# A region's lo halves by a negative copy and an adding transfer, with a new order of steps

### Which function is being tuned?

```python
x = x + ffn(conv(x, cond, weights, biases, mod_w, mod_b))

# ffn, rows n of 1024 channels
logits = y @ gate_w.T + expert_bias
top1 = argmax(logits)
base_out = y @ W_up.T
z = einsum('nh,erh->ner', y, lora_A)
out = base_out + (z[n, top1] @ lora_B[top1].T)
```

### Which lines change?

The lo half of the last region (`r = 2`, the only one in `ADDED`) is no longer made by VectorE. GpSimd waits for the hi half, writes its negative into the lo plane, and then issues a DMA that reads W from HBM again and adds it onto that plane, so lo = -hi + W. This is done once for each half of four chunks. TensorE waits for that transfer instead of `wt_lo[2]`, and the four `ffn_lo(2, ...)` steps leave VectorE's list. Beside this, the order of the steps on ScalarE, VectorE and TensorE is new from the start to the end of their lists; the steps themselves are the same. The diff is cut: of the three long lists the first parts are shown.

```diff
@@ -64,6 +64,8 @@
 
     H_TAB, HS_TAB, Q_TAB, R_TAB, BLOCKS = 0, 4, 6, 10, 16
     THREE = 2
+    ADDED = (2,)
+    NEGATED = [(r, half) for r in ADDED for half in range(2)]
     TAP0 = 10
     EDGES = 2
     MOD_B, CONV_B, E_BIAS, MOD_W = B, B + L, B + 2 * L, B + 2 * L + E
@@ -193,7 +195,8 @@
         htab_hi, htab_lo, qrtab_hi, qrtab_lo = sems("htab_hi htab_lo qrtab_hi qrtab_lo")
         wt_hi = [sem(f"wt_hi{r}") for r in range(3)]
         wt_lo = [sem(f"wt_lo{r}") for r in range(3)]
-        bt_hi, bt_ready = sems("bt_hi bt_ready")
+        bt_hi, bt_ready, wt_neg = sems("bt_hi bt_ready wt_neg")
+        wt_sum = [sem(f"wt_sum{r}{half}") for r, half in NEGATED]
 
         xs_edge_ready, h_raw_ready, h_col_ready = sems("xs_edge_ready h_raw_ready h_col_ready")
         he_psum, ue_psum, ve_psum, ye_psum = sems("he_psum ue_psum ve_psum ye_psum")
@@ -385,6 +388,19 @@
                 pool.wait_ge(v1n_step, 1)
                 nc.gpsimd.tensor_tensor(V1n[:, 1:4, :], V1n[:, 1:4, :], inner, ALU.add).then_inc(v1n_ready, 1)
 
+            def negate_hi(r, half):
+                pool.wait_ge(wt_hi[r], half + 1)
+                c0, c1 = CH // 2 * half, CH // 2 * (half + 1)
+                nc.gpsimd.tensor_scalar(ffn_part(LO, r, c0, c1), ffn_part(HI, r, c0, c1).bitcast(F32), -1.0, None,
+                                        ALU.mult).then_inc(wt_neg, 1)
+
+            def add_raw(r, half):
+
+                pool.wait_ge(wt_neg, NEGATED.index((r, half)) + 1)
+                c0, c1 = CH // 2 * half, CH // 2 * (half + 1)
+                nc.gpsimd.dma_start(ffn_part(LO, r, c0, c1), (ffn_w0, ffn_w1, ffn_w2)[r][:, c0:c1, :].bitcast(F32R),
+                                    accum_op=ALU.add).then_inc(wt_sum[NEGATED.index((r, half))], 16)
+
             def y_table():
                 pool.wait_ge(y_taps_ready, 1)
                 nc.gpsimd.tensor_copy(y_tab[0:C, 1:4, :], y_sum[0:C, 0, 1:4, :])
@@ -411,6 +427,10 @@
             y_columns(0, 0)
             y_columns(0, 1)
             y_columns(1, 0)
+            negate_hi(2, 0)
+            add_raw(2, 0)
+            negate_hi(2, 1)
+            add_raw(2, 1)
             y_columns(1, 1)
             lora_lo()
             y_columns(2, 0)
@@ -568,91 +588,91 @@
...
             h_table0(0)
+            square_weights()
             h_table0(1)
-            square_weights()
             root()
+            edge_taps()
             t_scale0(0)
             t_scale0(1)
-            edge_taps()
             h_from_psum(0, 0)
             split_x(1, 0)
             q_scale0(0)
+            q_scale0(1)
+            scale_t(1, 0)
+            qr_table_hi()
+            h_from_psum(0, 1)
+            scale_t(1, 1)
             h_columns(0, 0)
-            q_scale0(1)
-            qr_table_hi()
-            scale_t(1, 0)
-            scale_t(1, 1)
-            split_x(1, 1)
             r_from_psum(0, 0)
             r_from_psum(0, 1)
             ffn_hi(0, 0)
-            h_from_psum(0, 1)
             q_split(1, 0)
+            q_split(1, 1)
+            h_columns(0, 1)
             ffn_hi(0, 1)
-            q_split(1, 1)
+            y_from_psum(0, 0)
+            ffn_hi(1, 0)
+            scale_t(2, 0)
+            split_x(1, 1)
+            scale_t(2, 1)
+            r_from_psum(1, 0)
+            yt_out(0, 0)
+            r_from_psum(1, 1)
+            y_from_psum(0, 1)
+            split_x(2, 0)
             h_from_psum(1, 0)
-            scale_t(2, 0)
-            h_columns(0, 1)
             h_columns(1, 0)
-            y_from_psum(0, 0)
-            scale_t(2, 1)
-            ffn_hi(1, 0)
-            yt_out(0, 0)
-            r_from_psum(1, 0)
-            y_from_psum(0, 1)
+            yt_out(0, 1)
             h_split(1, 0)
-            r_from_psum(1, 1)
+            q_split(2, 0)
+            h_from_psum(1, 1)
...
@@ -981,128 +1001,124 @@
...
+            y_taps()
+            qr_table_lo()
             scale_t(1, 1)
             r_odd_from_psum(0, 0)
             r_odd_from_psum(0, 1)
+            edge_v_scale()
             r_sums(0, 0)
-            edge_v_scale()
             edge_v_bias()
-            r_sums(0, 1)
+            h_differences(0, 0)
             ffn_lo(0, 0)
-            ffn_lo(0, 2)
-            split_x(1, 1)
             edge_y_scale()
             q_split(1, 0)
             edge_y_bias()
             q_split(1, 1)
+            ffn_lo(0, 2)
             h_differences(0, 1)
+            r_sums(0, 1)
+            y_from_psum(0, 0)
+            ffn_lo(0, 4)
+            ffn_lo(0, 6)
+            r_odd_from_psum(1, 0)
+            split_x(1, 1)
             scale_t(2, 0)
-            y_from_psum(0, 0)
+            yt_out(0, 0)
+            x_differences(2, 0)
+            y_from_psum(0, 1)
+            scale_t(2, 1)
+            r_odd_from_psum(1, 1)
             h_differences(1, 0)
-            r_odd_from_psum(1, 0)
-            r_odd_from_psum(1, 1)
-            yt_out(0, 0)
-            ffn_lo(0, 4)
+            yt_out(0, 1)
             r_sums(1, 0)
-            scale_t(2, 1)
-            y_from_psum(0, 1)
             h_split(1, 0)
+            ffn_lo(1, 0)
+            ffn_lo(1, 2)
+            ffn_lo(1, 4)
             r_split(1, 0)
-            ffn_lo(0, 6)
-            yt_out(0, 1)
-            ffn_lo(1, 0)
+            ffn_lo(1, 6)
+            split_x(2, 0)
+            q_split(2, 0)
+            h_differences(1, 1)
+            y_from_psum(1, 0)
             r_sums(1, 1)
-            x_differences(2, 0)
-            q_split(2, 0)
...
@@ -1311,7 +1327,10 @@
                     c, (w, m) = k // 3, PASS[k % 3]
                     if j == 0 and k % 6 == 0:
                         pe.wait_ge(wt_hi[r], c // (CH // 2) + 1)
-                        pe.wait_ge(wt_lo[r], c // 2 + 1)
+                        if r in ADDED:
+                            pe.wait_ge(wt_sum[NEGATED.index((r, c // (CH // 2)))], 16)
+                        else:
+                            pe.wait_ge(wt_lo[r], c // 2 + 1)
                     mm = pe.matmul(fB[r][:, 0:n], YT[:, j % 2, w, c, :], WT[:, m, c, n0:n0 + n], start=(k == 0), stop=(k == FP - 1))
                 if r == 0 and end == FP:
                     mm.then_inc(z_psum, 1)
@@ -1345,8 +1364,8 @@
             make_q0()
             edge_u()
             make_r0()
+            edge_v()
             conv_h(1, 0)
-            edge_v()
             make_q(1)
             edge_y()
             conv_y0(0)
@@ -1356,88 +1375,88 @@
...
             make_q(2)
-            conv_y(1, 0)
             ffn(0, 0, 0, 6)
             ffn(0, 0, 6, 12)
             ffn(0, 0, 12, 18)
             ffn(0, 0, 18, 24)
             ffn(0, 1, 0, 6)
+            ffn(0, 1, 6, 12)
+            conv_y(1, 0)
+            ffn(0, 1, 12, 18)
+            conv_h_sum(2, 0)
             turn_y(1, 0)
-            ffn(0, 1, 6, 12)
-            ffn(0, 1, 12, 18)
             ffn(0, 1, 18, 24)
+            make_r(2)
+            conv_h_parts(2, 0)
             conv_y(1, 1)
-            make_r(2)
-            conv_h_sum(2, 0)
+            turn_z(0)
             ffn(0, 2, 0, 6)
             ffn(0, 2, 6, 12)
-            ffn(0, 2, 12, 18)
-            conv_h_sum(2, 1)
-            turn_z(0)
-            conv_h_parts(2, 0)
-            turn_y(1, 1)
-            conv_h_parts(2, 1)
             low_rank(0, 0)
             low_rank(0, 1)
+            conv_h_sum(2, 1)
+            turn_y(1, 1)
+            ffn(0, 2, 12, 18)
+            ffn(0, 2, 18, 24)
+            low_rank(0, 2)
+            conv_h_parts(2, 1)
             make_q(3)
-            ffn(0, 2, 18, 24)
+            conv_y(2, 0)
             ffn(1, 0, 0, 6)
             ffn(1, 0, 6, 12)
             ffn(1, 0, 12, 18)
-            low_rank(0, 2)
             ffn(1, 0, 18, 24)
...
```

More of the change, by code:

```diff
@@ L595, in _ @@
-            h_columns(0, 1)
             h_columns(1, 0)
-            y_from_psum(0, 0)
-            scale_t(2, 1)
-            ffn_hi(1, 0)
-            yt_out(0, 0)
-            r_from_psum(1, 0)
-            y_from_psum(0, 1)
+            yt_out(0, 1)
             h_split(1, 0)
-            r_from_psum(1, 1)
+            q_split(2, 0)
+            h_from_psum(1, 1)
+            h_columns(1, 1)
+            ffn_hi(1, 1)
             r_split(1, 0)
-            h_from_psum(1, 1)
-            yt_out(0, 1)
@@ L608, in _ @@
-            scale_t(3, 0)
-            ffn_hi(1, 1)
-            q_split(2, 0)
+            ffn_hi(2, 0)
+            ffn_hi(2, 1)
             q_split(2, 1)
-            h_columns(1, 1)
             y_from_psum(1, 0)
-            scale_t(3, 1)
             h_split(1, 1)
             r_split(1, 1)
[L617 to L623, removed]
             lora_hi()
@@ L625, in _ @@
             h_sum_out(2, 0)
+            scale_t(3, 0)
+            yt_out(1, 0)
+            r_from_psum(2, 0)
+            y_from_psum(1, 1)
+            scale_t(3, 1)
+            split_x(2, 1)
+            h_columns(2, 0)
             z_out(0)
-            h_sum_out(2, 1)
             r_from_psum(2, 1)
```

(152 more changed lines are left out.)

### What does the profiler show before the change?

The page is one execution under the profiler, slowest core; times in us unless marked ns, Lnnn a source line. Parts: engine busy times, 40 slices in busy tenths (PEclk is TensorE's granted clock), DMA queues, the critical chain, the costliest instruction groups (busy, mean ns, idle before and its releaser), DMA issues.

```text
span 111.2 us, 1923 instructions; the slowest of 8 cores (110.0 to 111.2 us)
## 1 busy us (share of the span) xinstructions
PE 104.0 (94%) x691; PEld 99.0 (89%) x691; DVE 84.2 (76%) x197; ACT 57.7 (52%) x107; POOL 10.8 (10%) x36
## 2 busy tenths in 40 slices
PE   4979969999999999999999999999999999999960
PEld 4868659989879999999999999999999999999950
DVE  5379999999999999999999979899869224250040
ACT  5150787999999379974564628462661032000000
POOL 6001350010023000008000002002000000000000
PEclk9999999999999999999999999999999999999999
DMA  3698889999502205600003930000000471005704
GB/s 81 106 264 148 247 230 300 322 310 314 212 25 65 77 6 172 186 18 0 0 6 139 164 75 0 3 6 0 0 0 6 169 159 49 0 0 203 146 28 189
DMA packets 5352, 12.30 MB, mean 111 GB/s; under 512 B 576, under 2 KB 2624, under 8 KB 5344
## 3 DMA queue, kind: packets, MB, share of 16 engines
q1 hardware_dynamic: 5344, 12.19, 39.3%
HBM read 10.09 MB, written 2.10 MB: 110 GB/s over the span
## 4 chain that ended last, share of the span: by engine, by line
PE 67%; DVE 7%; DMA 6%; issue 6%; ACT 6%; SPq 6%; DVEq 0%; ACTq 0%
PE f1B L1315 15%; PE f2B L1315 12%; PE f0B L1315 12%; PE yB L1286 8%; DMA X<-x_pairs 6%; PE qrB L1259 3%; PE tB L1299 3%; PE h0B L1286 2%; PE qrB L1239 2%; ACT WT L563 2%; PE h1B L1286 2%; PE qrB L1251 2%; PE h0B L1205 1%; PE h1B L1205 1%; DVE Y L890 1%
## 5 line engine op out<-in xcount | busy, mean ns | idle before, releaser
L1315 PE MATMUL f2B<-WT,YT 128*128 128x384 f32 x96 | 18.5, 340 | 0.0
L1315 PE MATMUL f1B<-WT,YT 128*128 128x384 f32 x96 | 18.3, 339 | 0.0
L1315 PEld LDWEIGHTS f1B<-WT,YT 128*128 128x128 f32 x96 | 16.5, 188 | 0.0
L1315 PEld LDWEIGHTS f2B<-WT,YT 128*128 128x128 f32 x96 | 16.5, 188 | 0.0
L1315 PE MATMUL f0B<-WT,YT 128*128 128x292 f32 x96 | 14.2, 298 | 0.0
L1315 PEld LDWEIGHTS f0B<-WT,YT 128*128 128x128 f32 x96 | 13.4, 189 | 0.0
L890 DVE SCALAR_TENSOR_TENSOR Y<-yB,d_all,mid 128x510 f32<-128x510 f32 x8 | 6.0, 746 | 5.5 <-ACT mid L544 4.6
L558 ACT ACTIVATE zT<-tB 96x128 fp32r<-96x128 f32 x4 | 1.1, 269 | 16.4 <-PE tB L1322 16.4
L1286 PE MATMUL yB<-G,RR 128*128 128x256 f32 x72 | 9.6, 282 | 0.0
L1286 PEld LDWEIGHTS yB<-G,RR 128*128 128x128 f32 x72 | 9.0, 189 | 0.0
L399 POOL COPY Y<-y_fix 128x2 f32<-128x2 f32 x8 | 3.8, 489 | 40.0 <-PE tB L1299 30.6
(11 more groups left out here) (179 smaller groups left out, 204.0 us busy)
## 6 DMA issues: line engine op xcount, KB each, us to landing
rows<-x SPq DMA_DIRECT2D x4, 512.0 KB, 6.1
X<-x_pairs SPq DMA_DIRECT2D x3, 512.0 KB, 7.0
rows<-ffn_w SPq DMA_DIRECT2D x2, 768.0 KB, 14.3
stage<-ffn_w SPq DMA_DIRECT2D x2, 768.0 KB, 13.1
out<-rows SPq DMA_DIRECT2D x3, 512.0 KB, 4.6
stage<-ffn_w SPq DMA_DIRECT2D x2, 584.0 KB, 10.3
X<-x_first SPq DMA_DIRECT2D x2, 256.0 KB, 5.3
stage<-lora_b SPq DMA_DIRECT2D x1, 384.0 KB, 3.4
```

What stands on the lines that cost most here:

```text
L1315: mm = pe.matmul(fB[r][:, 0:n], YT[:, j % 2, w, c, :], WT[:, m, c, n0:n0 + n], start=(k == 0), stop=(k == FP - 1))
```

### What were the times without the change?

| What | Before |
|---|---|
| Time, median of 3 runs (lowest to highest) | 113.92 us (113.43 to 114.25) |
| The profiled execution's own time | 112.95 us |
| Its span on the slowest core | 111.2 us |
| TensorE matmuls busy | 104.0 us (94%) |
| VectorE busy | 84.2 us (76%) |
| ScalarE busy | 57.7 us (52%) |
| GpSimd busy | 10.8 us (10%) |
| Mean DMA rate over the span | 111 GB/s |
| Spans of the eight cores | 110.0 to 111.2 us |

### What did the forecast say?

The prediction took TensorE to bound the kernel almost everywhere. From 113.9 us it took 0.9 us won in the ramp and added 0.4 us of waits, giving 113.4 us, range 111.8 to 116.2 us.

### Did it help?

The edit cost 7.4% of the run time.

The kernel became slower. The changed kernel took 121.69 us median of four executions, against 113.77 us for the kernel before on the same chip; the ratio is 1.0738 with a 95% interval of 1.0669 to 1.0808. One execution of the changed kernel took 574.37 us. It is also the profiled one, and the ratios here leave such disturbed executions out, so that they are not always the quotient of the medians: in it the weight loads of TensorE took 914 ns instead of 188 ns on the slowest core. Core 4 was not touched by that (its weight loads took 188 ns, its span was 118.2 us, and the other executions have core spans of 117.2 to 120.5 us), so the profile after is read on core 4.

What follows compares the result with a forecast made beforehand.

Steps and rivals of the forecast that it cites:

- 0.27 for slower: Whole kernel: chance 0.27 of being slower by over 1%, beside 0.39 for within 1% and 0.34 for faster by over 1%.
- TensorE bounds the kernel and has no slack to give back: TensorE matmuls: 8.00 of 8 us busy from 36 to 44 us, nearly full from 12 to 36 us.
- Four subtractions leave VectorE, 3.8 us: VectorE: four 128x768 subtractions of 0.950 us go; they ran beside a full TensorE, so nothing is gained directly.
- 0.4 us on the path: Last region's lo halves: waits from the GpSimd pass, adding transfers and queued LoRA subtraction, put at 0.4 us.
- The new order wins 0.9 us of the ramp: Ramp to 36 us: reordered steps win 0.9 us of TensorE's idle time.
- The two hi halves come about 4 us earlier: Last region on ScalarE: the new order moves the hi halves, begun at 43.2 us before, about 4 us earlier.
- a negation takes 2.5 us: GpSimd pass over 128x1536 for each half: estimated 2.5 us, from a two-input row of 2.38 us.
- A transfer takes 6 us with issue: Adding transfer of each half: 2.5 us for 786 KB at 316 GB/s, 6 us with issue, latency and adding.
- 50 and 53 us: Last region's lo halves: forecast times at which the first and second would be there.
- the 49 and 52 us that were forecast: Last region on TensorE: forecast times at which the first and second halves would be wanted.
- The strongest way to the other side: Adding transfers 5 us each above estimate, or slow to issue from GpSimd; TensorE stands for 3 us, about 116.5 us.

### Why was the prediction wrong?

The prediction was 113.4 us, range 111.8 to 116.2 us, with 0.27 for slower; it measured 121.69 us, 7.4% slower.

The main cause is a collision between GpSimd and VectorE. GpSimd's two new passes over 128x1536 read SBUF, and a VectorE instruction with two SBUF operands that begins during such a pass stands until about 1 us before the recorded end of the pass: one of 0.47 us took 3.45, one of 0.42 us took 3.70. VectorE feeds TensorE in that stretch, so TensorE was idle for 6 us between 36 and 60 us, where it had not been idle at all. With the same order and no transfers, a memset in place of the negation brought the ratio from 1.0707 to 1.0261, about 5 of the 8 us. In the old order, two such negations alone made the kernel 2.1% slower (1.46% to 2.78%).

The new order is a second cause. Alone, with no negation and no transfer and VectorE's four lo steps put back in, it took 119.36 us, 4.9% slower. There a GpSimd pass of the kernel before, the LoRA subtraction, now met routing on VectorE (an instruction of 0.22 us took 1.97 us), and two of the four steps stood ahead of what TensorE waited for. The two causes add up to more than the whole (4.9 and 4.5 points of 7.4), as both make VectorE late in the same stretch.

The Trainium skill, "SBUF — State Buffer", section "Who interferes with whom", states that a VectorE instruction with two SBUF inputs contends with a GpSimd instruction that reads SBUF, and not with one that only writes it; the traces agree on both halves, with 3.45 us beside the negation and 0.48 us beside the memset. The kernel before had one such pass and lost nothing by it: beside the LoRA subtraction (49.93 to 52.31 us) every VectorE instruction that began had an operand in PSUM (`tB`, `yB`, `qrB`) and took its usual length:

```profile
...
49.98 0.68 DVE L896 TENSOR_TENSOR YT<-tB,YT 128x512 fp32r<-128x512 f32 x1
50.58 0.74 DVE L890 SCALAR_TENSOR_TENSOR Y<-yB,d_all,mid 128x510 f32<-128x510 f32 x1
51.35 0.42 DVE L871 TENSOR_SCALAR R<-qrB,E 64x192 f32<-64x192 f32 x1
...
```

Point by point:

- TensorE bounds the kernel and has no slack to give back: right. From 36 to 60 us it had been busy throughout; with the change it was idle for 6.0 us there, and the span grew by 7.0 us.
- Four subtractions leave VectorE, 3.8 us, and that gives nothing directly: no run separates that, but it was taken as the whole effect on VectorE. This is the step that failed. The GpSimd passes were put down only as a delay of their own result, 0.4 us on the path. That delay held TensorE nowhere; the passes took 7.9 us from VectorE instead, and TensorE was idle for 6.0 us.
- The new order wins 0.9 us of the ramp, of 1.2 us idle from 12 to 36 us and about as much before: wrong. TensorE's idle time went from 1.2 to 1.84 us in the one and from 2.11 to 1.52 us in the other, 3.31 to 3.36 us together. With memsets for the last region's lo halves and the LoRA subtraction on VectorE, so that GpSimd reads nothing in these passes, the new order still was at 1.0202 (1.0035 to 1.0369).
- The two hi halves come about 4 us earlier, and a negation takes 2.5 us: ScalarE began them 5.5 us earlier, at 37.7 us, and a negation took 4.59 us. I scaled from a row of another form, and took less for an element than that row has: 2.38 us for 1,024 is 2.3 ns, the negation took 3.0 ns.
- A transfer takes 6 us with issue: it took 8.6 us. The two landed at 52.8 and 58.7 us and not at 50 and 53 us. TensorE came still later, at 56.6 and 59.8 us. At the 49 and 52 us that were forecast it would have waited for both, so it is luck that these errors did not show.
- The strongest way to the other side, slow transfers and 116.5 us: the sign came out as on this side, by luck, for another reason: the transfers were 2.6 us above the estimate and TensorE never waited for one. Without the transfers the kernel took 121.82 us, ratio 1.0707 against 1.0738.

A part was not in the prediction at all: what a wait can cost beyond its length. In the new order with VectorE's four steps back in, a core that kept the full clock behind its 2.6 us wait ended at 115.5 us, and one whose granted clock fell to 0.50 behind the same wait at 118.5 us; another whose clock fell as well ended at 115.1 us. So the fall cost between nothing and 3 us, and the time is that of the slowest of eight cores. It does not explain the main loss: cores with a mean granted clock of 1.000 took 117.4 to 118.3 us with the change and 110.0 to 111.2 us before.

What stays open: the 2% that are left with no collision at all. The interval is wide. The clock is not the whole of it, as 1.4 us of some 2.3 us are left between cores at full clock, and the mean granted clock over all cores of the executions that the ratio counts was 0.989, no lower than the 0.986 of the kernel before on that chip. Which waits of the new lists make the rest was not told apart. One cause of the 119.36 us of the new order alone is my own placing of VectorE's four steps, so that run is not the new order at its best.

The Trainium skill, "DMA: Bandwidth & Descriptors", section "Anatomy of one DMA — SWDGE (gpsimd) path", fits a transfer issued from GpSimd with 2.0 us + bytes / 436e3; for 786 KB an estimate by it is 3.8 us. The adding transfer took 8.6 us here, of which 1.3 to 1.5 us is the issue, so the measurement decides.

### What carries over to other kernels?

Before moving work from VectorE to GpSimd, list what VectorE does during the new pass: if it begins an instruction with two SBUF operands there and the pass reads SBUF, add most of what is left of the pass to VectorE's chain (here 1.4 to 3.3 us for each instruction that stood, of passes of 2.4 to 5.1 us), and set that against what was taken off. In these runs VectorE took its usual time beside a GpSimd pass that only writes, and with an operand in PSUM beside one that reads. Where TensorE is full, a wait of some microseconds can have a slower clock behind it, and the slowest of all cores sets the time: here 0 to 3 us more on a core.

### What did the runs show that was not expected?

- The cast of 128x64, with one operand, also stood: 1.84 us beside the LoRA subtraction against 0.20 us. Two operands are not the only way into the collision. The section of the Trainium skill named above ("SBUF — State Buffer", "Who interferes with whom") names casts among the instructions that can take the port pair shared with GpSimd, when their operands meet certain conditions; the 1.84 us agrees.
- GpSimd takes 4.58 us to negate 128x1536 and 2.76 us for two memsets of that plane, 1.4 us each. Two negations back to back took 8.63 us.
- The VectorE instruction that stands ends some 0.6 us before the recorded end of GpSimd's negation (43.25 against 43.84 us), and the next one then runs at its usual length. With its usual length taken off its end, it was let go 1.0 to 1.1 us before the recorded end in all four cases at hand: twice in the changed kernel, and twice where the negations were put into the old order (2.12 instead of 0.76 us, and 3.56 instead of 0.95 us). Beside the LoRA subtraction it was 0.2 us (1.97 instead of 0.22 us, with the new order alone).
- It goes the other way too. In the kernel before, a GpSimd copy of 128x2 that elsewhere takes 0.19 us took 1.62 us from 32.59 us on, beside two VectorE instructions with two SBUF operands that ran until 34.16 us.
- In one execution of the changed kernel and one of the kernel with the memset, weight loads of TensorE or whole cores ran far slower (574.37 and 239.27 us in all), at a granted clock of 1.000 on the slowest core. No run here tells why.
